# The attention's output product with the weights stationary, in a decoder layer on one core

**Profile.** How to read it: one execution, slowest core, us unless ns; L and a number is a source line. 1 busy time by engine, 2 the same in 40 slices (tenths; PEclk the granted TensorE clock), 3 DMA queues, 4 the chain that set the end, 5 groups by cost and what they waited for, 6 DMA issues and landing times.

```text
span 475.0 us, 10493 instructions
## 1 busy us (share of the span) xinstructions
PE 422.4 (89%) x3528; PEld 318.8 (67%) x3543; DVE 328.7 (69%) x933; ACT 221.9 (47%) x430; POOL 262.5 (55%) x382
## 2 busy tenths in 40 slices
PE   5866989999999999999999987979589999999950
PEld 5354556667676676667766566868547899999950
DVE  6755656775877767776864569998745567777764
ACT  1331655553556645554754526565156434444410
POOL 8700764766767647777572615545174775555440
PEclk9975989999999999999999999999779999999995
DMA  8432132222122221225002680000011132225106
GB/s 281 170 98 71 36 94 65 64 58 57 43 70 68 69 68 36 53 66 151 3 3 71 167 376 0 1 2 1 8 50 56 51 84 74 68 70 160 59 35 177
DMA packets 31233, 37.24 MB, mean 78 GB/s; under 512 B 5756, under 2 KB 22812, under 8 KB 30796
## 3 DMA queue, kind: packets, MB, share of 16 engines
q1 hardware_dynamic: 28764, 29.31, 22.2%
q0 software_dynamic: 2416, 7.25, 4.0%
HBM read 14.13 MB, written 9.56 MB: 50 GB/s over the span
## 4 chain that ended last, share of the span: by engine, by line
PE 69%; DVE 14%; SPq 6%; issue 4%; DMA 4%; ACT 2%; DVEq 0%; POOL 0%; POOLq 0%
PE ps L1274 10%; PE ps L1252 9%; PE ps L1289 8%; PE ps L1463 7%; PE ps L1473 6%; SPq L332 5%; PE ps L1229 3%; PE ps L1426 3%; PE ps L1417 3%; PE ps L1224 3%; PE ps L1216 3%; PE ps L1203 3%; DVE cstat L1029 2%; DVE cstat L1057 2%; PE ps L1178 1%
## 5 line engine op out<-in xcount | busy, mean ns | idle before, releaser
L621 ACT ACTIVATE probT<-ps 128x1024 f32<-128x1024 f32 (+3 forms) x128 | 88.2, 702 | 72.8 <-PE ps L1274 72.5
L497 POOL TENSOR_SCALAR_AFFINE_SELECT probT<-probT 128x256 f32<-128x256 f32 x128 | 52.2, 408 | 98.8 <-ACT probT L621 98.6
L788 DVE CUSTOM_DVE_ANT_0 ps<-ps,c_V 128x384 f32<-128x384 f32 (+1 forms) x128 | 78.0, 642 | 15.1 <-PE ps L1252 14.9
L1274 PE MATMUL ps<-big,lstack 98*128 98x512 f32 (+3 forms) x256 | 74.0, 380 | 3.8 <-DMA big<-mT 3.5
L1252 PE MATMUL ps<-lstack,big 96*128 96x128 f32 (+3 forms) x256 | 73.8, 387 | 4.0 <-ACT wB L563 2.1
L1274 PEld LDWEIGHTS ps<-big,lstack 98*128 98x128 f32 x256 | 42.1, 195 | 32.1 <-issue 28.4
L491 POOL TENSOR_TENSOR early<-probT 128x768 f32<-128x768 f32 x32 | 58.4, 1825 | 0.0
L537 POOL DMA_INDIRECT y_tokens<-ystage,y_row x39 | 38.1, 976 | 34.9 <-DVE ystage L1113 33.7
L1252 PEld LDWEIGHTS ps<-lstack,big 96*128 96x128 f32 x256 | 48.8, 209 | 4.6 <-DVE negm L788 1.1
L791 DVE TENSOR_REDUCE negm<-ps 128x2 f32<-128x512 f32 (+1 forms) x48 | 31.8, 687 | 27.7 <-PE ps L1255 17.8
L1289 PE MATMUL ps<-probT,latent 128*32 128x128 f32 (+3 forms) x512 | 48.3, 451 | 0.0
(11 more groups left out here) (199 smaller groups left out, 776.8 us busy)
## 6 DMA issues: line engine op xcount, KB each, us to landing
big<-qhi SPq DMA_DIRECT2D x128, 64.0 KB, 2.0
big<-qlo SPq DMA_DIRECT2D x64, 64.0 KB, 2.0
x_slots<-probT POOLq DMA_DIRECT2D x1, 2515.5 KB, 8.3
xg<-x_slots SPq DMA_DIRECT2D x39, 64.5 KB, 2.0
f_up<-in_wup SPq DMA_DIRECT2D x1, 2304.0 KB, 8.8
f_dn<-in_wdown SPq DMA_DIRECT2D x1, 2304.0 KB, 13.7
probT<-y_tokens SPq DMA_DIRECT2D x4, 512.0 KB, 5.1
value_scratch<-c_V SPq DMA_DIRECT2D x8, 154.0 KB
```

The lines of the kernel that those rows point to most:

```text
L497: nc.gpsimd.affine_select(out=probT[:, n % PIECES, :, 0:P], in_=probT[:, n % PIECES, :, 0:P], compare_op=ALU.is_ge, fill=0.0, base=0, patt ...
L621: nc.scalar.activation(probT[:, n % PIECES, :, 0:w], ps[:, 2 + 2 * (n % 2):4 + 2 * (n % 2), 0:w], ACT.Exp).then_inc(s["probs_ready"], 1)
L788: nc.vector.tensor_tensor_reduce(sc, sc, mask_add[:, L - w:L], -1.0, -2.0 * NEG, ALU.add, ALU.min, neg_max[:, u % 2, heads[0], j:j + 1]).t ...
L1274: last = nc.tensor.matmul(ps[:, bank, 0:w], lstack[:, b * L + i * P:b * L + (i + 1) * P], qstack[b % 2][:, h, i * P:L], start=True, stop=True)
```

**Timings so far.**

| what | before |
|---|---|
| time, median of 3 runs | 475.68 us (475.42 to 476.79) |
| profiled execution, its own time | 476.85 us |
| profiled execution, span | 475.0 us |
| TensorE matmuls busy (PE) | 422.4 us, 89% of the span |
| VectorE busy (DVE) | 328.7 us, 69% |
| ScalarE busy (ACT) | 221.9 us, 47% |
| GpSimd busy (POOL) | 262.5 us, 55% |
| mean granted TensorE clock | 0.951 of full speed |
| output product, L1229: matmul instructions, busy | 128, 15.4 us |

**Computes.**

```python
q_blhd = jnp.einsum('bld,dhk->blhk', x_bld, Wq)
latent_bll = jnp.einsum('bld,dc->blc', x_bld, Wkv_down)
...
attn = jax.nn.softmax(jnp.where(mask, attn, neg_inf), axis=-1)
y_blhd = jnp.einsum('bhqk,bkhd->bqhd', attn, v_blhd)
return jnp.einsum('bqhd,hdo->bqo', y_blhd, Wout)
...
x = x + _L0_attn_ref(_layernorm(x, axis=-1), ...)
```

**Patch.** The 16 matmuls of one batch entry (four token tiles by four groups, each with 128 columns moving and `ynT` stationary) become four matmuls with `wB` stationary and 512 tokens moving, summed over the groups. Their result has channels on the partitions. ScalarE copies it to a new buffer `outT`, TensorE transposes it back in four pieces, and VectorE adds that to `xs` as before. The new use of the bank, `outT`, stands where `out` stood; `out` follows one step later, in the units and in the cross-attention's loop. The wait that guards the rewriting of `ynT` now names `outT`.

```diff
-            if t == 0 and g == 1 and b >= 1:
-                uses.append(("out", b - 1))
+            if t in (0, 1) and g == 1 and b >= 1:
+                uses.append((("outT", "out")[t], b - 1))
...
-        LAST_USES = [("den", NU - 1), ("spread", NU - 1), ("out", B - 1)]
+        LAST_USES = [("den", NU - 1), ("spread", NU - 1), ("outT", B - 1), ("out", B - 1)]
...
+        outT = sb("outT", [P, L])
...
+                elif kind == "outT":
+                    act.wait_ge(s["misc_full"], i + 1)
+                    nc.scalar.activation(outT[:, :], pb, ACT.Copy).then_inc(s["misc_free"], 1)
...
+                if t == 3:
+                    misc(("outT", B - 1))
...
                     if g == 0 and b >= 1:
-                        dve.wait_ge(s["misc_full"], MISC[("out", b - 1)] + 1)
+                        dve.wait_ge(s["misc_full"], MISC[("outT", b - 1)] + 1)
...
+                elif kind == "outT":
+                    for g in range(G):
+                        last = nc.tensor.matmul(pb, wB[:, g, :], ynT[:, g, :], start=g == 0, stop=g == G - 1)
                 else:
+                    pe.wait_ge(s["misc_free"], MISC[("outT", a)] + 1)
                     for j in range(TB):
-                        for g in range(G):
-                            last = nc.tensor.matmul(pb[:, j * D:(j + 1) * D], ynT[:, g, j * P:(j + 1) * P], wB[:, g, :],
-                                                    start=g == 0, stop=g == G - 1)
+                        last = nc.tensor.transpose(pb[:, j * P:(j + 1) * P], outT[:, j * P:(j + 1) * P], ident[:, :])
...
-                if t == 3:
-                    misc(("out", B - 1))
+                if t in (3, 4):
+                    misc((("outT", "out")[t - 3], B - 1))
```

**Predicted.** TensorE was taken to bound the kernel at the first three output products: 0.47 + 0.15 - 0.12 = 0.5 us each, 1.5 together, less 0.1 at the last, +1.4, forecast as +1.2: 476.9 us, 8 in 10 between 475.9 and 477.9.

**After the run.** The kernel needs nearly the same time, 0.50% more.

| what | before | after |
|---|---|---|
| time, median of 22 runs each | 476.58 us | 478.12 us |
| ratio, 95% interval | | 1.0050 (1.0028 to 1.0073) |
| profiled execution, its own time | 476.85 us | 477.62 us |
| profiled execution, span | 475.0 us | 475.9 us |
| TensorE matmuls busy | 422.4 us | 423.8 us |

The change made the kernel slower by about 0.5%, some 2.4 us, between 1.3 and 3.5 us by the interval. The ratio is not the quotient of the two medians, here or in the experiments; the medians lie 1.54 us apart, which the interval holds too. Executions some 6 us longer occur with both kernels (3 of 22 each), and a comparison with only four runs has a wide interval for that reason.

A forecast was written before the change was run, and what follows sets the result against it.

The forecast's parts named there:

- TensorE bounds the kernel at these products: First three output products: matmul groups follow almost without a gap, so TensorE's issue time counts in full, 3.60 us before.
- the wide product saves almost nothing, 0.12 us: Output product: four wide matmuls take 3.48 us against 3.60 for sixteen products, weight loads being already hidden.
- four transposes cost 0.47 us: Behind each output product: the four new transposes come 0.12 us apart and hold TensorE for 0.47 us.
- a stall of 0.1 to 0.2 us is left before the transposes: First three products: TensorE's wait for ScalarE's copy, beyond what score products cover, counted as 0.15 us each.
- The time of the copy, 0.99 us: After each product: ScalarE's copy is done about 0.99 us after the next matmul group may start.
- The cover: Between product and transposes: score products fill 0.8 to 0.9 us of the wait for ScalarE's copy.
- the last product gains 0.1 us: Last output product: VectorE, starved 2.60 us, gets its cross score product sooner, transposes coming behind it; 0.1 us gained.
- little gaps in TensorE's row would take up 0.2 us of the sum of 1.4 us: TensorE's row: little gaps may absorb some of the +1.4 us sum, so the forecast is +1.2.
- The strongest way to the slower side: Larger stalls, from delayed exponentials and row maxima: 0.3 us more each time, ending at 477.9 us; chance of slower 0.40.

**Why the prediction was wrong.**

The main cause: at each of the first three output products TensorE stands about half a microsecond for ScalarE's copy of the wide result and then issues four transposes for 0.44 us, while the wide product itself is only 0.15 us cheaper than the sixteen narrow ones. Taking the wait away gave back 0.44 and 0.46 us at the first two products and 0.50 at the third. 0.50 + 0.44 - 0.15 = 0.79 us at the third and 0.74 at the others, where the traces show 0.80 each time: TensorE has no slack there. The 0.06 us left at the first two stays open. The prediction was 476.9 us, with 475.9 to 477.9 as its range and no measurable change as the likeliest outcome; the kernel took 478.12 us, a ratio of 1.0050, just past the top of the range.

- That TensorE bounds the kernel at these products, so that its issue time counts in full: right. Issuing the transposes twice added 0.43 to 0.47 us to each of the three stretches.
- That the wide product saves almost nothing, 0.12 us, since the same columns stream and the loads were hidden: right. With the product alone turned round it took 0.15 us less. In the kernel before, a weight load's record lasts 0.19 us while pairs of load and matmul follow each other every 0.1125 us; the loads lie under the matmuls. The Trainium skill, "TensorE: Matmul & The Clock Gate", section "Step-by-step: what each phase is for", says that a load into the background weight buffer is pulled ahead of running matmuls. The trace agrees in so far as fp32 loads on the full array lie under the matmuls; into which buffer they go it does not show.
- That four transposes cost 0.47 us: right, 0.44 measured.
- That a stall of 0.1 to 0.2 us is left before the transposes, priced at 0.15: this is the step that failed. It measured 0.45 to 0.50 us (0.50 with the value products moved behind the third product, 0.44 and 0.46 with the transposes moved two steps later, at the first two). The time of the copy, 0.99 us from when TensorE may go on to the first transpose, was about right: the transposes began 4.48 us after the product's start (117.35 against 112.87), 1.03 after the 3.45 us for which the turned product holds TensorE. The cover was not: the prediction counted a row of four score matmuls, 0.8 to 0.9 us, as lying between product and transposes. That row merges the matmuls of two steps, two of 512 columns and two of 384, and only the first two lie between, 0.47 us. 0.99 - 0.47 = 0.52. The row (118.19 us, "98x512 f32 x4") is labelled by its first form alone, and the order of calls in the code, one pair of score matmuls at each step, would have told it.
- That the last product gains 0.1 us: right, 0.14, from VectorE's starvation of 2.60 us falling to 2.46.
- That little gaps in TensorE's row would take up 0.2 us of the sum of 1.4 us: no sign of it, as each stretch grew by the whole of what the wait, the transposes and the product add up to.
- The strongest way to the slower side was named as larger stalls, 0.3 us more each time, ending at 477.9 us. The size was right, 3 x 0.3 us, but by luck, as the reason was wrong: with a further copy of 0.62 us in front of the exponentials the stretches stayed within 0.02 us, and in the kernel after VectorE's next row maximum behind the third product began about as far ahead of TensorE's sums of the denominators as before (229.06 against 229.58 us, in the kernel before 228.34 against 228.89). The stall is TensorE's own wait for the first copy.

With each of the three stretches as measured, the sum is 3 x 0.80 - 0.14 = 2.26 us, and the measured ratio gives 2.4. How far the time lay from the forecast is in part chance: the forecast counted from 475.68 us, the median of three runs, and the median of 22 is 476.58. From there its +1.2 us would have ended at 477.8, inside the range, with the stall as wrong as before, and 2.26 us would have ended at 478.8, above the 478.12 measured. The stretches of the traces, and not the distance of the total, show which step failed.

**What to carry to other kernels.**

Turning a product round so that the weights stay put saves next to nothing (0.15 us of 3.60 here) where the loads already run under the matmuls; what has to be paid for the layout, the copy and the transposes back, is then a pure addition to the engine that bounds. Before pricing a wait that other work should cover, count from the program which instructions stand in between, and not from a merged row of the profile. A step that is moved away from its wait can land in the queue of another engine: moving the transposes two steps later won 0.45 us at the first two products, where VectorE had room, and lost over a microsecond at the third, where it had none.

**What the runs showed of the hardware.**

- Matmul records hide part of the cost of a wait. The idle before the transposes reads 0.32 us, while taking the wait away gave back 0.44 to 0.50; the records of matmuls that follow each other overlap, which can account for it.
- An fp32 transpose of 128x128 has a record of 272 to 300 ns and costs TensorE 0.11 us when several follow each other. The Trainium skill, "TensorE: Matmul & The Clock Gate", section "Part 4: PE-mode transpose", gives about 275 ns for a bf16 transpose in a kernel. The fp32 record here has the same length; as a price in a row of transposes, the doubled ones measured 0.44 us for four.
- A queue of small transfers can hold back a TensorE that comes early. With the product alone turned round the row maxima were ready 1.26 us earlier than in the kernel before, 1.03 us of it from a shorter opening of that execution, and their transfer was issued within 0.03 us of the same moment, behind copies issued 0.62 us apart; TensorE then stood idle 0.44 us. A lead won early in a kernel can so be lost later, whatever won it.
